# A graph transformer layer on one core: tiles turned one tile later, products begun one tile later, a quarter of each shuffle issued by GpSimd

## The edit

VectorE turns tile i-1 where it turned tile i, between the bias and the denominator of tile i. The products with v begin one tile later, and the two halves of their inner dimension are cut at 5 instead of 6. The operations of ScalarE and VectorE that prepare them are moved to suit. Of a group's 16 shuffle transfers, the 4 of the last quarter of rows are issued by GpSimd and counted on a semaphore of their own, `moved_last`. At the end the statistics of the first three pairs stand before the second-last projection.

```diff
--- before.py
+++ after.py
@@ -34,7 +34,7 @@
 EDGES = 3
 TERMS = ((0, 0), (0, 1), (1, 0))
 SPANS = ((0, 512), (512, 1024), (1024, N))
-HALVES = ((0, 6), (6, TILES))
+HALVES = ((0, 5), (5, TILES))
 MASKED = 1e30
 FLOOR = 1e6
 NOFLOOR = 3e38
@@ -47,13 +47,26 @@
 WIDE = tuple(SQ * t for t in TOGETHER)
 COLS = tuple(min(4 * w, N - f) for w, f in zip(WIDE, FIRST))
 MOST = max(COLS)
-SHUFFLE = 16 * 16
+SHUFFLE = 12 * 16
+SHUFFLE_LAST = 4 * 16
 
 
 def place(t):
 
     j = min(t // 2, GROUPS - 1)
     return j, t - 2 * j
+
+
+def attended(i):
+
+    h, t = i // TILES, i % TILES
+    if t < 3:
+        return GROUPS * h - 2, (0, 4, 8)[t], (4, 8, TILES)[t]
+    return GROUPS * h + (t - 1) // 2 - 2, (HALVES[1][0], 0)[t % 2], (TILES, HALVES[0][1])[t % 2]
+
+
+def begun(i):
+    return attended(i)[0]
 
 
 def program(nc, x, adj, wq, wk, wv, wout, y):
@@ -197,6 +210,7 @@
         summed, rden_ready, normed = sem("summed"), sem("rden_ready"), sem("normed")
         blocked = sem("blocked")
         moved = [sem(f"moved{b}") for b in range(2)]
+        moved_last = [sem(f"moved_last{b}") for b in range(2)]
         pt_hi, pt_lo, av_done = sem("pt_hi"), sem("pt_lo"), sem("av_done")
         o_hi, o_lo, y_done, y_added = sem("o_hi"), sem("o_lo"), sem("y_done"), sem("y_added")
         x_again, rows_turned, z_made = sem("x_again"), sem("rows_turned"), sem("z_made")
@@ -339,7 +353,7 @@
                 sp.wait_ge(pt_clear, 2)
                 if g >= 2:
                     sp.wait_ge(av_done, 2 * (g - 2) + 2)
-                for a in range(4):
+                for a in range(3):
                     w = min(WIDE[j], COLS[j] - a * WIDE[j])
                     for q in range(4):
                         nb = len(range(q, BLOCKS, 4))
@@ -457,14 +471,32 @@
             for b in range(2):
                 nc.gpsimd.memset(pt_lo_t[b][3 * SQ:P, TILES - 1, :].bitcast(FP32), 0.0).then_inc(pt_clear, 1)
             pool.wait_ge(pt_clear, 2)
+            def shuffle_last(g):
+
+                h, j = g // GROUPS, g % GROUPS
+                src = turned[g % 2][:, 0:BLOCKS * WIDE[j]].rearrange("p (b w) -> p b w", w=WIDE[j])
+                dst = pt_lo_t[g % 2][:, :, :].bitcast(FP32)
+                pool.wait_ge(blocked, h * TILES + 2 * j + TOGETHER[j])
+                pool.wait_ge(pt_clear, 2)
+                if g >= 2:
+                    pool.wait_ge(av_done, 2 * (g - 2) + 2)
+                w = min(WIDE[j], COLS[j] - 3 * WIDE[j])
+                for q in range(4):
+                    nb = len(range(q, BLOCKS, 4))
+                    pool.dma_start(dst[SQ * q:SQ * q + SQ, 0:nb, 3 * WIDE[j]:3 * WIDE[j] + w],
+                                   src[3 * SQ:P, q:BLOCKS:4, 0:w]).then_inc(moved_last[g % 2], 16)
+
             for i in range(H * TILES):
                 h, t = i // TILES, i % TILES
                 if i + 2 < H * TILES:
                     split_q(i + 2)
+                if t % 2 == 0 and t < TILES - 1 and GROUPS * h + t // 2 > 0:
+                    shuffle_last(GROUPS * h + t // 2 - 1)
                 if t in (2, 3):
                     split_v(h, t - 2)
                 if t == 4:
                     split_wo(h)
+            shuffle_last(GROUPS * H - 1)
 
         @block.scalar
         def _(act):
@@ -532,6 +564,7 @@
                 k0, k1 = HALVES[half]
                 c = COLS[g % GROUPS]
                 act.wait_ge(moved[g % 2], SHUFFLE * (g // 2 + 1))
+                act.wait_ge(moved_last[g % 2], SHUFFLE_LAST * (g // 2 + 1))
                 if g > 0:
                     act.wait_ge(av_done, 2 * (g - 1) + half + 1)
                 nc.scalar.activation(pt_hi_t[:, k0:k1, 0:c], pt_lo_t[g % 2][:, k0:k1, 0:c].bitcast(FP32), ACT.Copy
@@ -556,23 +589,22 @@
 
             for i in range(H * TILES):
                 h, t = i // TILES, i % TILES
-
-                g = GROUPS * h + t // 2 - 2
-                if t in (3, 4):
-                    values_high(h, t - 3)
+                if t in (4, 5):
+                    values_high(h, t - 4)
+                if (t == 0 or t % 2 == 1 and t >= 3) and begun(i) >= 0:
+                    high(begun(i), 1)
                 if t == TILES - 1 and h < H - 1:
                     for c in range(3):
                         split_k(h + 1, c)
-                if t % 2 == 0 and t >= 2 and g >= 0:
-                    high(g, 1)
                 exp(i)
+                if t % 2 == 0 and t >= 2 and begun(i + 1) >= 0:
+                    high(begun(i + 1), 0)
                 normalise(i)
-                if t % 2 == 1 and g >= 0:
-                    product_high(g)
-                if t % 2 == 1 and g + 1 >= 0:
-                    high(g + 1, 0)
+                if t % 2 == 0 and t >= 2 and begun(i) >= 0:
+                    product_high(begun(i))
 
             g = GROUPS * H - 1
+            high(g - 1, 1)
             product_high(g - 1)
             high(g, 0)
             high(g, 1)
@@ -658,6 +690,7 @@
                 dve.wait_ge(normed, i + 1)
                 if g >= 2:
                     dve.wait_ge(moved[g % 2], SHUFFLE * (g // 2))
+                    dve.wait_ge(moved_last[g % 2], SHUFFLE_LAST * (g // 2))
                 nc.vector.transpose(dst[:, :, SQ * s:SQ * s + SQ],
                                     prob[i % 2][:, :].rearrange("p (b w) -> p b w", w=SQ)).then_inc(blocked, 1)
 
@@ -690,21 +723,22 @@
                 split_k(0, c)
             for i in range(H * TILES):
                 h, t = i // TILES, i % TILES
-                g = GROUPS * h + t // 2 - 2
                 bias(i)
                 if t == TILES - 1 and h < H - 1:
                     for c in range(3):
                         split_k(h + 1, c)
-                if t % 2 == 0 and t >= 2 and g >= 0:
-                    low(g, 1)
+                if i > 0:
+                    turn_blocks(i - 1)
                 denominator(i)
-                if t % 2 == 0 and t >= 2 and g > 0:
-                    add(g - 1)
-                turn_blocks(i)
-                if t % 2 == 1 and g >= 0:
-                    product_low(g)
-                if t % 2 == 1 and g + 1 >= 0:
-                    low(g + 1, 0)
+                if (t == 0 or t % 2 == 1 and t >= 3) and begun(i) >= 0:
+                    low(begun(i), 1)
+                    if begun(i) > 0:
+                        add(begun(i) - 1)
+                if t % 2 == 0 and t >= 2:
+                    if begun(i + 1) >= 0:
+                        low(begun(i + 1), 0)
+                    if begun(i) >= 0:
+                        product_low(begun(i))
 
             def statistics(n):
                 p = PAIRS[n]
@@ -733,10 +767,14 @@
                                             rstd[0:rows, t:t + 1], ALU.subtract, ALU.mult).then_inc(z_normed, 1)
 
             g = GROUPS * H - 1
+            turn_blocks(H * TILES - 1)
+            low(g - 1, 1)
+            add(g - 2)
+            for n in range(3):
+                statistics(n)
             product_low(g - 1)
             add(g - 1)
-            for n in range(4):
-                statistics(n)
+            statistics(3)
             low(g, 0)
             low(g, 1)
             finish(0, 0, TILES - 3)
@@ -855,28 +893,23 @@
                 last.then_inc(rows_turned, 1)
 
             for i in range(H * TILES):
-                h, t = i // TILES, i % TILES
-                g = GROUPS * h + t // 2 - 3
+                g, k0, k1 = attended(i)
                 scores(i)
-                if t >= 2 and t % 2 == 0:
-                    if g >= 0:
-                        project(g)
-                    if g + 1 >= 0:
-                        attend(g + 1, 0, 6 if t < TILES - 1 else 4)
-                elif t >= 2 and g + 1 >= 0:
-                    attend(g + 1, 6, TILES)
-                elif t < 2 and h > 0:
-                    attend(GROUPS * h - 2, (4, 8)[t], (8, TILES)[t])
+                if k0 == 0 and g > 0:
+                    project(g - 1)
+                if g >= 0:
+                    attend(g, k0, k1)
             g = GROUPS * H - 1
-            attend(g - 1, 4, TILES)
+            project(g - 2)
+            attend(g - 1, 0, TILES)
+            for n in range(3):
+                rows_back(n)
             project(g - 1)
-            for n in range(4):
-                rows_back(n)
+            rows_back(3)
             attend(g, 0, TILES)
             project(g)
             for n in (4, 5):
                 rows_back(n)
-
 
 # ---- launch: one core; inputs and output as the reference has them ----
 def kernel(x, adj, L0_gnn_Wq, L0_gnn_Wk, L0_gnn_Wv, L0_gnn_Wout):
```

## The computation

```python
q, k, v = ((x @ W).reshape(8, 1354, 256) for W in (Wq, Wk, Wv))     # x is 1354 x 256, each W 256 x 2048
a = jnp.einsum('hnd,hmd->hnm', q, k) * 256 ** -0.5
a = a + adj + adj                                                    # adj is 1354 x 1354, mostly zero
mask = adj == 0.0
a = softmax(jnp.where(mask, -1000000.0, a), axis=-1)
a = jnp.where(mask, 0.0, a)
out = jnp.einsum('hnm,hmd->hnd', a, v).transpose(1, 0, 2).reshape(1354, 2048)
y = layernorm(x + out @ Wout)
```

## Baseline

| what | before |
|---|---|
| median of three runs | 1081.49 us |
| profiled execution, its own time | 1076.03 us |
| span of the profiled execution | 1074.2 us |
| TensorE matmuls busy | 960.3 us (89%) |
| VectorE busy | 624.9 us (58%) |
| ScalarE busy | 515.7 us (48%) |
| GpSimd busy | 261.5 us (24%) |
| mean granted TensorE clock | 0.957 |
| share of the DMA engines' time in the hardware queue | 71.8% |

### Profiler output for the unedited kernel

One profiled execution on the slowest core, in us unless ns is written; L12 is line 12 of the kernel. 1 busy time (PEld: TensorE's weight loads), 2 busy tenths in 40 slices (PEclk: granted clock), 3 DMA queues, 4 the chain that ended last, 5 costly groups with the idle time before them and its releaser, 6 DMA issues.

```text
span 1074.2 us, 14500 instructions
## 1 busy us (share of the span) xinstructions
PE 960.3 (89%) x5588; PEld 862.2 (80%) x5588; DVE 624.9 (58%) x822; ACT 515.7 (48%) x557; POOL 261.5 (24%) x234
## 2 busy tenths in 40 slices
PE   7999994978989998999899979989998999989955
PEld 6999973657878887888788869878987888888845
DVE  5212332036765757576676676676577576757563
ACT  4333321436455645655464645555555564565530
POOL 0000001015222413241334135221522251324100
PEclk9999998988999999999899999999999899999987
DMA  8469978558869686869576867777785868676731
GB/s 303 190 239 314 315 261 306 240 153 214 213 182 214 171 199 182 223 148 234 148 220 144 259 162 192 203 204 163 215 186 179 203 179 192 186 183 144 171 69 52
DMA packets 272504, 213.58 MB, mean 199 GB/s; under 512 B 233842, under 2 KB 250784, under 8 KB 269034
## 3 DMA queue, kind: packets, MB, share of 16 engines
q1 hardware_dynamic: 272436, 212.66, 71.8%
HBM read 110.70 MB, written 42.29 MB: 142 GB/s over the span
## 4 chain that ended last, share of the span: by engine, by line
PE 41%; DVE 23%; ACT 12%; SPq 9%; DMA 8%; issue 6%; POOL 0%; DVEq 0%; ACTq 0%
PE ps L826 18%; PE ps L805 15%; DVE pt_lo L669 6%; SPq L346 6%; ACT prob L528 5%; DVE turned L661 5%; PE ps L779 5%; ACT prob L520 5%; DMA edge<-in_adj 5%; DVE prob L640 4%; PE ps L790 2%; SPq L278 2%; PE ps L839 2%; DVE k_lo L628 2%; DVE absent L614 1%
## 5 line engine op out<-in xcount | busy, mean ns | idle before, releaser
L826 PE MATMUL ps<-pt_hi,v_hi 128*128 128x256 f32 (+3 forms) x880 | 258.6, 294 | 20.1 <-DVE pt_lo L669 19.4
L520 ACT ACTIVATE prob<-prob,nmin 128x1354 f32<-128x1354 f32 x88 | 125.7, 1429 | 276.9 <-DVE nmin L640 276.9
L826 PE MATMUL ps<-pt_lo,v_hi 128*128 128x256 f32 (+3 forms) x880 | 255.6, 291 | 0.0
L826 PE MATMUL ps<-pt_hi,v_lo 128*128 128x256 f32 (+3 forms) x880 | 255.1, 290 | 0.0
L805 PE MATMUL ps<-k_hi,q_hi 128*128 128x512 f32 x528 | 204.1, 387 | 32.3 <-DVE nmin L640 19.0
L661 DVE STREAM_TRANSPOSE turned<-prob 128x1376 f32<-128x1376 f32 x88 | 141.8, 1612 | 107.2 <-ACT prob L528 107.2
L805 PE MATMUL ps<-k_lo,q_hi 128*128 128x512 f32 x528 | 201.9, 382 | 0.0
L805 PE MATMUL ps<-k_hi,q_lo 128*128 128x512 f32 x528 | 200.3, 379 | 0.0
L429 POOL TENSOR_TENSOR q_hi<-qraw,zeros 128x256 fp32r<-128x256 f32 x88 | 83.8, 952 | 433.8 <-PE ps L805 258.4
L826 PEld LDWEIGHTS ps<-pt_hi,v_hi 128*128 128x128 f32 (+1 forms) x880 | 168.3, 191 | 26.2 <-issue 26.2
L826 PEld LDWEIGHTS ps<-pt_lo,v_hi 128*128 128x128 f32 (+1 forms) x880 | 168.3, 191 | 0.0
(11 more groups left out here) (81 smaller groups left out, 1135.6 us busy)
## 6 DMA issues: line engine op xcount, KB each, us to landing
edge<-e_spill SPq DMA_DIRECT2D x85, 677.0 KB, 5.6
pt_lo<-turned SPq DMA_DIRECT2D x384, 88.0 KB, 2.3
kraw<-k_spill SPq DMA_DIRECT2D x8, 1354.0 KB, 6.2
qraw<-q_spill SPq DMA_DIRECT2D x8, 1354.0 KB, 8.3
v_spill<-v_out SPq DMA_DIRECT2D x10, 1024.0 KB, 4.9
vraw<-v_spill SPq DMA_DIRECT2D x8, 1280.0 KB
pt_lo<-turned SPq DMA_DIRECT2D x128, 80.0 KB, 2.3
pt_lo<-turned SPq DMA_DIRECT2D x72, 132.0 KB, 2.9
```

The lines of the kernel that those rows point to most:

```text
L520: nc.scalar.activation(prob[b][:, 0:N], prob[b][:, 0:N], ACT.Exp, bias=nmin[:, b:b + 1], scale=-1.0, accum_out=dsum[:, b:b + 1]).then_inc( ...
L826: last = nc.tensor.matmul(o_ps[:, d, 0:c], v2[a][0:rows, k, d * P:(d + 1) * P], p, start=k == 0 and n == 0, stop=k == TILES - 1 and n == 2)
```

## A guess before measuring

The prediction took TensorE's own instructions plus the gaps between them as the bound. Waits and last-group issues saved 39 us, 12 us were given back: -27 us, so 1054 us, range 1030 to 1080 us.

## Timing with the edit

New time over old: 0.983, so faster.

The kernel after takes 1061.91 us, the median of four runs (1059.99 to 1064.26), against 1081.7 us before in the same comparison. The ratio is 0.983 with a 95% interval of 0.9806 to 0.9853: 1.7% faster, about 20 us. The prediction was 1054 us.

The account below looks back on a forecast made before the run.

Parts of the forecast that it names:

- The waits that were to go: TensorE's waits behind VectorE and GpSimd: nearly all of 24.9 us, most of 7.7, half of 12.0 go, about 36 us.
- The given-back term for q: Head changes: q arrives about 1 us later, TensorE about 2 us sooner; waits grow 1 to 2 us a head, about 10.
- The end: Last group's path: SyncE issues 12 transfers instead of 16, which take 11.49 us, so about 2.9 us go.
- some 2 us for this at the start: Start of the products: the first ones begin one tile later, giving back about 2 us of unfilled TensorE.
- The way to the other side: GpSimd issues of 3 us or more: TensorE waits about 1 us in each of 40 groups, about 1095 us; slower 0.15.

Follow-up runs that it names:

- run 82: Not a label of a run: the text says that over the whole run TensorE's 82 waits in the kernel before became 34 in the kernel after.

## Review

### Why the prediction was right, and which term was mis-sized

**The outcome.** The kernel became 19.8 us faster (1081.7 to 1061.9 us), where the prediction had 27 us, within its range. The main cause is the new order of tiles: TensorE no longer waits in the middle of each head for VectorE, and two tiles with their group take 16.70 us instead of 18.11. Over the run 82 waits became 34, and TensorE's busy time for the same matmuls fell by 12.6 us. The sum of the waits did not fall (105.0 us before, 106.6 after), because what went in the middle of the heads came back at their ends, where TensorE now waits 5.4 us on average for the next head's q. With only the q load moved in front of a shuffle, the changed kernel took 1022.4 us, so 39.5 us were lost there. The new order needed GpSimd's part of the shuffle to gain at all: without it the kernel took 1084.0 us.

**The waits that were to go: right.** The prediction took 36 us of TensorE's waits for the product's low part, the blocks' low part and the bias to vanish over all eight heads. Between 250 and 1000 us those three fell from 44.6 to 12.1 us, by 32.5. The reason given, that VectorE need no longer wait for the normalisation of the same tile, was right as well: with the turning alone put back in the changed kernel, the waits for the product's low part rose from 22.1 to 79.9 us over the run, and the time was 1143.4 us.

**The given-back term for q: the step that was mis-sized.** The prediction let the waits for q grow by 1 to 2 us a head, 10 us in all. They grew from 11.2 to 46.8 us over the run, by 35.6: 28.7 us at the seven head changes (4.1 us each) and 6.9 us in the first head, where one wait of 3.8 us is no matter of the load but of GpSimd's split of q behind its split of v. At the head changes the mechanism was the one named: the fourth group's shuffle waits for products that now end a tile later, and the q load stands behind it in SyncE's queue. The size of TensorE's lead was wrong. The prediction had TensorE reach q about 2 us sooner and q arrive 1 us later. At the head change near 515 us TensorE was ready 5.7 us sooner (509.36 instead of 515.05 us), and the load left 0.2 us later; over all changes TensorE was ready 4.9 us after the load's issue, where it had been 9.7 us. Slow scores came on top, so one wait costs 5.2 + 1.8 = 7.0 us, seven of them 49 us; loading q early won 39.5 us, while 11 us of other waits took their place.

**What it did not count: a wait costs more than its idle time.** The prediction priced a wait by its idle time. Counted so, with its terms as measured, the change would have gained nothing. What gained is busy time: over six heads 14.7 of the 17.5 us, and only 2.8 us are idle time. A projection of 12 matmuls between two short waits took 1.71 us, and 1.45 us without them, at full clock both times; some 0.25 us for each wait that is gone makes 10 to 12 us. That is an estimate. Behind a long wait the clock counts too: behind the 5.2 us wait for q the granted clock was 0.65, and the scores took 5.55 us instead of 3.74. The Trainium skill (TensorE: Matmul & The Clock Gate, What's actually happening) says that the default state is throttled and activity releases it; this trace agrees, since the granted clock fell from full to 0.73 on average in the wait, and matmuls start 0.43 us apart right after it and 0.23 us apart a few matmuls on.

**In part luck.** That the time fell inside the range owes something to two misses of opposite sign. All terms of the prediction are idle time, 27 us less in sum; the traces show 1.6 us more, mainly since the waits for q grew by 26 us more than was allowed for. The busy time of TensorE had no term and fell by 12.6 us. (The traces are of single executions, 11.7 us apart; the medians are 19.8 us apart, so these sizes are no better than that.)

**GpSimd's quarter: worth more inside the new order than alone.** The prediction gave it 2.9 us at the end. Alone on the kernel before it won 5 us (1080.3 to 1075.0 us). The reordering without it was slightly slower than before (1084.0 us against 1080.3). Both together gave 1061.9. In front of the q load sixteen issues on SyncE took 13.5 us on average in the new order and twelve 10.5, TensorE's wait for q averaged 7.80 us instead of 5.40, and this was paid at every head change. With the q load in front of the shuffle the quarter is worth 9.5 us (1032.0 to 1022.4).

**The end: wrong in sign.** The prediction had 2.9 us less for the last group, from 12 issues instead of 16. These issues did get shorter by that much, 11.7 to 9.1 us, but they no longer set the end. The stretch from the last head's split of k to the end grew from 155.3 to 161.0 us. The products that stand a tile later leave 36 more matmuls there, 6.1 us more of TensorE's busy time; the prediction had put some 2 us for this at the start. And the chain now runs through VectorE, where the statistics of three pairs of tiles stand before the second-last product's low part and a fourth before the last blocks' low part; before, VectorE did them while it waited for the last shuffle. With these after the low parts the kernel took 1055.0 us, 6.9 us less.

**The way to the other side did not happen.** The prediction named it: if an issue by GpSimd takes some 3 us, its splits and the last quarter of each group come late. An issue took 0.62 us (98.7 us for 160), and the kernel with only that part moved was no slower (1075.0 us).

**The cut of the inner dimension** at 5 instead of 6 had no term. With the cut back at 6 the changed kernel took 1074.4 us, so it is worth 12.5 us, more than half of the net gain. TensorE waited 48 times instead of 34 then, and 32.7 us instead of 22.1 for the product's low part; whether that is all of it is open.

### What to carry to other kernels

When products are shifted against the tiles that feed them, follow every load that stands in a queue behind something that waits for those products: here one 1.35 MB load behind a shuffle cost 39.5 us, twice the net gain, and moving it in front was three lines. Shifts of a software pipeline are to be judged together: the turning shifted alone made this kernel 64 us slower, the products alone 65 us, and the pair gained. Count how often the bounding engine stops, and not only for how long: here the waits added up to the same time before and after, and fewer of them were faster. Put work that nobody waits for yet (statistics, the next group's splits) behind work that the bounding engine waits for: two such moves gave 6.9 and about 5 us.

### What the runs showed of the hardware

- An issue on SyncE has no fixed price. Sixteen took 10.6 to 14.3 us in the kernel before (median 11.3, 0.71 us each) and 10.6 to 14.8 us in the new order without GpSimd; twelve took 7.9 to 11.9 us beside GpSimd's four (median 9.3, 0.77 us each). The dearest were mostly those of the fourth group, 12.5 us on average before and 10.5 after. With the 1.35 MB load of q issued just in front of them, these twelve took 13.6 us, and sixteen 17.2.
- Beside GpSimd's issues SyncE's are a little dearer: the first twelve of a group took 8.3 to 8.6 us as a median in three kernels in which SyncE issued all sixteen, and the twelve 9.1 to 9.3 us in three in which GpSimd issued four. It is a comparison of kernels; nothing else shows the cause.
- Landing did slow with the second issuer: the 88 KB transfers of SyncE took 2.3 us from issue to landing before and also in the new order without GpSimd, and 3.2 us after; GpSimd's took 3.7 us. The Trainium skill (DMA: Bandwidth & Descriptors, Issuing engines are not separate DMA queues) says that issuing from several engines saves only the sequencer's time, usually small beside the transfer. The first half agrees with these rows; the second doesn't hold for this shuffle, where at the end of the kernel before sixteen issues took 11.1 us and the last landed 2.1 us behind them.
- A wait of 5.2 us on TensorE lowered the granted clock for some nine matmuls behind it and cost 1.8 us more. Waits of 0.5 and 0.4 us left the clock full, and still the 12 matmuls between them took 1.71 us instead of 1.45.
